# Split seams and levels taken earlier, joined lag sums, and part of the own convolution moved to ScalarE and GpSimd

## The diff under test

Of the own convolution, channel tiles 0 to 2 are no longer summed on VectorE: ScalarE writes three scaled copies of the projection for each (9 operations), and GpSimd adds them in three operations of 384 elements. The preparation of the third block's weights on GpSimd (`prep3`, L787 to L819) moves from ahead of `w_heads` to between the second and third layernorm. The product of z moves to another bank, off the wait for the own taps. The products of B and C for the past are made as rows of 224 in four products, copied, and turned in two transposes, in place of two sets of eight products. The seam is cut into two halves of 256 channels, each over all earlier tokens. Two levels come earlier in TensorE's and VectorE's lists. In the expert block `x1` is added by a product with the identity in PSUM, and the layernorm reads PSUM. In the attention block v is laid out for all ten pairs of batches, so that VectorE multiplies once for each half and sums both halves at once; the lag counts take three operations with one wait less; some warm-up products are left out.

```diff
-WARM_START, WARM_GATE, WARM_NORM, WARM_MASK, WARM_ROUTE, WARM_VALUES, WARM_HEADS = (11, 2, 2, 2), (2, 1), 8, 2, 6, 4, (3, 3)
+WARM_START, WARM_GATE, WARM_NORM, WARM_MASK, WARM_ROUTE, WARM_VALUES, WARM_HEADS = (11, 2, 2, 2), (2, 1), 8, 2, 6, (2, 4), (1, 2)
...
-            pe.wait_ge(in_z, 16)
-            pe.wait_ge(hT_own_ready, B)
-            pe.wait_ge(own_taps, HALO * MX)
-            for kd in range(KD):
-                mm = pe.matmul(PS[:, 5, :], hT_own[:, kd, :], w_z[:, kd, :], start=(kd == 0), stop=(kd == KD - 1))
-            mm.then_inc(z_ps, 1)
-            past_channels(5)
-
-            def past_products(pair):
-
-                pe.wait_ge(xc_ready, pair * (MZ + 1) + 1)
-                if pair:
-                    pe.wait_ge(cb_past_sb, C)
-                else:
-                    pe.wait_ge(cb_own_sb, 1)
-                for b in range(2 * pair, 2 * pair + 2):
-                    for c in range(C):
-                        mm = pe.matmul(past_psum(c, b), xc[:, MB, b, c * P:c * P + ROWS[c]],
-                                       xc_own[:, MC, b * OWN:(b + 1) * OWN], start=True, stop=True)
+            def past_products():
+
+                pe.wait_ge(xc_ready, MZ + 2)
+                pe.wait_ge(cb_own_sb, 1)
+                for b in range(B):
+                    mm = pe.matmul(PS[b * OWN:(b + 1) * OWN, 3, 0:PAST], xc_own[:, MC, b * OWN:(b + 1) * OWN],
+                                   xc[:, MB, b, :], start=True, stop=True)
+                mm.then_inc(cb_rows_ps, 1)
+
+            def past_products_turned():
+
+                pe.wait_ge(cb_rows_sb, 1)
+                for c in range(C):
+                    mm = pe.transpose(past_psum(c), cb_rows[:, c * P:c * P + ROWS[c]], ident[:, :])
                 mm.then_inc(cb_past_ps, 1)
             def level(lv):
                 pe.wait_ge(cbm_ready, 1)
-                if lv == 0:
+                if lv == 1:
                     pe.wait_ge(term_ready, 1)
-                if lv == 1:
...
+            def seam(g):
+
+                pe.wait_ge(past_taps[HALO], len(UNITS) - 2 + g)
+                pe.wait_ge(past_src_ready, past_units(len(UNITS) - 2 + 2 * g))
+                pe.wait_ge(cb_past_sb, C)
...
                     for b in range(B):
-                        mm = pe.matmul(PS[b * OWN:(b + 1) * OWN, bank, 0:tiles * P], cb_past[0:ROWS[c], c * B + b, :],
-                                       past_src[0:ROWS[c], b // 2, c, b % 2, first_tile * P:(first_tile + tiles) * P],
+                        mm = pe.matmul(PS[b * OWN:(b + 1) * OWN, SEAM_BANKS[g], 0:HALF_HID], cb_past[0:ROWS[c], c * B + b, :],
+                                       past_src[0:ROWS[c], b // 2, c, b % 2, g * HALF_HID:(g + 1) * HALF_HID],
...
+            pe.wait_ge(in_z, 16)
+            pe.wait_ge(hT_own_ready, B)
+            pe.wait_ge(ex_sb, 1)
+            for kd in range(KD):
+                mm = pe.matmul(PS[:, Z_BANK, :], hT_own[:, kd, :], w_z[:, kd, :], start=(kd == 0), stop=(kd == KD - 1))
+            mm.then_inc(z_ps, 1)
             pe.wait_ge(xc_own_ready, 2)
             for m in range(MZ):
                 mm = pe.transpose(PS[:, 4, m * P:(m + 1) * P], xc_own[:, m, :], ident[:, :])
             mm.then_inc(xs_own_ps, 1)
             pe.wait_ge(ex_sb, 2)
             pe.matmul(PS[:, 3, H:H + P], xc_own[:, MB, :], xc_own[:, MC, :], start=True, stop=True).then_inc(cb_own_ps, 1)
+            past_channels(5)
             past_by_token(1)
             past_channels(6)
             past_by_token(2)
             past_by_token(3)
...
+            past_products()
             past_by_token(4)
             level(2)
             past_channels(9)
-            past_products(1)
+            past_products_turned()
             past_by_token(6)
+            level(0)
             past_by_token(7)
-            level(0)
+            level(1)
             past_by_token(8)
-            level(1)
             past_by_token(9)
-            pe.wait_ge(term_ready, 2)
-            pe.wait_ge(cb_past_sb, 2 * C)
-            seam(past_units(len(UNITS)) - 1, SEAM_BANKS[0], 0, MZ - 1)
-            seam(past_units(len(UNITS)), SEAM_BANKS[1], MZ - 1, 1)
+            seam(0)
+            seam(1)
             pe.wait_ge(past_taps[HALO], len(UNITS))
...
-            keep_warm(WARM_MASK)
+            pe.matmul(PS[:, X2_BANK, 0:D], ident[:, :], x1[:, :], start=True, stop=False)
             pe.wait_ge(in_experts, 16)
...
+                    mm = pe.matmul(PS[:, X2_BANK, 0:D], pm[:, e, m, :], experts_w[:, e, m, :],
+                                   start=False, stop=(m == KD - 1 and e == E - 1))
...
                 keep_warm(WARM_HEADS[kd])
...
+            def own_scaled(tap):
+                for m in range(3):
+                    act.activation(by_batch(own_part[:, tap - 1, m, :]), own_psum(m)[:, :, HALO - tap:HALO - tap + OWN],
+                                   ACT.Identity, scale=conv_w[:, m, HALO - tap:TAPS - tap]).then_inc(own_parts, 1)
+
             own_first_tap(0)
+            own_scaled(1)
             own_first_tap(1)
+            own_scaled(2)
             def unit_silu(n):
                 m, pair = UNITS[n]
...
+            for group in range(2):
+                act.wait_ge(*((own_taps, 3 * HALO) if group else (own_mixed, HALO)))
+                mine = xc_own[:, 3 * group:3 * group + 3, :]
+                act.activation(mine, mine, ACT.Silu).then_inc(xc_own_ready, 1)
+            first_tap(4)
             act.wait_ge(w_past_ps, 1)
...
-            for group in range(2):
-                act.wait_ge(own_taps, 3 * HALO * (group + 1))
-                mine = xc_own[:, 3 * group:3 * group + 3, :]
-                act.activation(mine, mine, ACT.Silu).then_inc(xc_own_ready, 1)
...
                        .then_inc(cb_past_sb, 1)
-            unit_silu(0)
-            unit_silu(1)
             act.wait_ge(z_ps, 1)
-            act.activation(z[:, :], PS[:, 5, :], ACT.Silu).then_inc(z_sb, 1)
-            first_tap(5)
+            act.activation(z[:, :], PS[:, Z_BANK, :], ACT.Silu).then_inc(z_sb, 1)
             act.wait_ge(xs_own_ps, 1)
             act.activation(xs_own[:, :], PS[:, 4, :], ACT.Copy).then_inc(xs_own_sb, 1)
             act.wait_ge(cb_own_ps, 1)
             act.activation(cb_own[:, :], PS[:, 3, H:H + P], ACT.Copy).then_inc(cb_own_sb, 1)
+            unit_silu(0)
+            unit_silu(1)
+            first_tap(5)
             unit_silu(2)
...
+            act.wait_ge(h3_ready, 1)
+            act.activation(x2[:, :], PS[:, X2_BANK, 0:D], ACT.Copy).then_inc(x2_ready, 1)
             act.wait_ge(pr_ps, 4)
-            act.activation(v[:, :, :], PS[:, 7, 0:DV].rearrange("p (k t) -> p k t", k=KD), ACT.Copy).then_inc(v_sb, 1)
+            for lag in range(B):
+                at, n = PAIR_AT[lag] * OWN, (B - lag) * OWN
+                act.activation(v[:, :, at:at + n], PS[:, 7, 0:DV].rearrange("p (k t) -> p k t", k=KD)[:, :, 0:n], ACT.Copy)\
+                   .then_inc(v_sb, 1)
...
-            pool.wait_ge(in_w3, 16)
-            pool.wait_ge(in_rows, 16)
...
-            ins.then_inc(w3_ready, 1)
-
-
-            pool.wait_ge(w_exp, 1)
-            pool.tensor_tensor(w_heads[:, :, 0:PAST], w_heads[:, :, 0:PAST], dt_heads[:, :, 0:PAST], ALU.mult)\
-                .then_inc(w_heads_ready, 1)
...
+            def own_mix(tap):
+
+                pool.wait_ge(own_tap3, 3)
+                pool.wait_ge(own_parts, 3 * tap)
+                if tap > 1:
+                    pool.wait_ge(own_mixed, tap - 1)
+                pool.tensor_tensor(xc_own[:, 0:3, :], xc_own[:, 0:3, :], own_part[:, tap - 1, :, :], ALU.add)\
+                    .then_inc(own_mixed, 1)
+
+            own_mix(1)
+            own_mix(2)
+            pool.wait_ge(w_exp, 1)
+            pool.tensor_tensor(w_heads[:, :, 0:PAST], w_heads[:, :, 0:PAST], dt_heads[:, :, 0:PAST], ALU.mult)\
+                .then_inc(w_heads_ready, 1)
+            own_mix(3)
+
...
@@ -876,6 +875,39 @@
             pool.tensor_tensor(rms[:, :], ms[:, 0:1], mhalf[:, 0:1], ALU.pow).then_inc(rms_ready, 1)
             pool.wait_ge(ln2, 3)
             pool.tensor_tensor(rs2[:, :], ve2[:, :], mhalf[:, 0:1], ALU.pow).then_inc(rs2_ready, 1)
+            pool.wait_ge(in_w3, 16)
+            pool.wait_ge(in_rows, 16)
...
+                                         ALU.subtract)
+            ins.then_inc(w3_ready, 1)
             pool.wait_ge(ln3, 3)
             pool.tensor_tensor(rs3[:, :], ve3[:, :], mhalf[:, 0:1], ALU.pow).then_inc(rs3_ready, 1)
...
                 dve.tensor_tensor_scan(dta_from[:, i, 0:PAST][:, ::-1], one_col[:, :].broadcast_to([P, PAST]),
                                        dta_heads[:, i, 0:PAST][:, ::-1], 0.0, ALU.mult, ALU.add).then_inc(scanned, 1)
-            own_tap(0, 2)
-            own_tap(0, 3)
             for tap in range(1, TAPS):
-                own_tap(1, tap)
+                own_tap(tap)
...
                               ALU.mult).then_inc(term_ready, 1)
             weigh_past(6)
```

(125 more changed lines are left out.)

102 lines of the change are left out of this document (34 added, 68 removed).

## What the kernel has to compute

```python
x = x + ssm(layernorm(x));  x = x + experts(layernorm(x), token_ids, ctx);  x = x + routed_attention(layernorm(x))

# ssm: HID 512, 64 heads of 8, state 128
zxbcdt = x @ W_in.T                                   # z 512 | xBC 768 | dt 64
xBC = silu(causal_conv(xBC, conv_w))                  # 4 taps over the tokens
dt = softplus(dt_raw + dt_bias); A = -exp(A_log); cum = cumsum(dt * A)
y = (C_i . B_j) * exp(cum_i - cum_j) * dt_j applied to xs_j, for j <= i, plus D * xs
yz = y * silu(z)
out = (yz * rsqrt(mean(yz * yz) + EPS) * norm_w) @ W_out.T
# experts: expert e of a token by its id; y = (silu(h @ W_e.T) * (h @ W_e.T)) @ W_e.T, W_e = ctx[e]
# attention: two-tap conv + silu over the batch axis (its sequence, length 4); q, k, v, g projections; rotary;
#   per-head argmax route from v . router_w; q scaled by score / count of the route so far;
#   o = (q k^T on equal routes, causal) v; per-head layernorm of o; out = (silu(g) * o) @ Wout
```

## Baseline

| what | measured |
|---|---|
| time, median of 3 runs | 85.2 us (85.11 to 85.32) |
| the profiled execution: its own time / its span | 85.04 us / 83.2 us |
| spans of the 8 cores | 82.8 to 83.2 us |
| granted TensorE clock of the cores | 0.994 to 1.0 of full speed |
| TensorE busy | 74.5 us (89%) |
| VectorE busy | 57.9 us (70%) |
| ScalarE busy | 36.4 us (44%) |
| GpSimd busy | 36.2 us (44%) |
| longest shares of the chain that ended last | TensorE 46%, VectorE 14%, GpSimd 13%, DMA 10% |
| GpSimd idle before `rs` L880, waiting for VectorE | 10.3 us |
| three own first taps on ScalarE (L635) | 0.87 us |
| VectorE, the multiplies of `pv` (L1152) and its sums (L1158) of one half | 1.24 us from 75.50 us |

### Profiler output for the unedited kernel

One profiled execution on the slowest core, in us unless ns is written; L12 is line 12 of the kernel. 1 busy time (PEld: TensorE's weight loads), 2 busy tenths in 40 slices (PEclk: granted clock), 3 DMA queues, 4 the chain that ended last, 5 costly groups with the idle time before them and its releaser, 6 DMA issues.

```text
span 83.2 us, 1467 instructions; the slowest of 8 cores (82.8 to 83.2 us)
## 1 busy us (share of the span) xinstructions
PE 74.5 (89%) x528; PEld 55.5 (67%) x528; DVE 57.9 (70%) x157; ACT 36.4 (44%) x88; POOL 36.2 (44%) x59
## 2 busy tenths in 40 slices
PE   3978899999994999999999999986999969989970
PEld 3977777494561466675764447875998959976830
DVE  1256699699999959999999767056263545977530
ACT  6026559394882898755364404300110014372520
POOL 2001102198989849999999972220000020500300
PEclk9999999999999999999999999999999999999999
DMA  0969999999971000000000000000000000000001
GB/s 8 189 185 306 289 289 312 311 335 348 333 285 45 12 0 0 0 0 0 0 0 0 0 0 4 8 0 0 0 0 0 0 0 0 8 0 0 0 0 63
DMA packets 3463, 6.93 MB, mean 83 GB/s; under 512 B 512, under 2 KB 1664, under 8 KB 3328
## 3 DMA queue, kind: packets, MB, share of 16 engines
q1 hardware_dynamic: 3456, 6.84, 26.8%
HBM read 6.71 MB, written 0.13 MB: 82 GB/s over the span
## 4 chain that ended last, share of the span: by engine, by line
PE 46%; DVE 14%; POOL 13%; DMA 10%; SPq 7%; issue 4%; ACT 1%; DVEq 0%; ACTq 0%; POOLq 0%
DMA rows<-in_packed 10%; PE PS L374 9%; SPq L258 7%; PE PS L540 5%; PE PS L343 4%; PE PS L546 4%; PE PS L454 4%; POOL v_half L803 4%; PE PS L470 4%; PE PS L524 2%; PE PS L479 2%; DVE xc L948 2%; PE PS L425 2%; PE PS L438 2%; POOL v_part L792 2%
## 5 line engine op out<-in xcount | busy, mean ns | idle before, releaser
L948 DVE SCALAR_TENSOR_TENSOR xc<-PS,small,xc 128x446 f32<-128x446 f32 (+2 forms) x30 | 19.2, 672 | 1.4 <-ACT xc L601 1.1
L343 PE MATMUL PS<-before_own 128*128 128x128 f32 x116 | 17.1, 297 | 1.3 <-DVE before_own L896 1.3
L343 PEld LDWEIGHTS PS<-before_own 128*128 128x128 f32 x116 | 16.0, 211 | 1.7 <-DVE before_own L896 1.3
L374 PE MATMUL PS<-hT,w_x 128*128 128x448 f32 x32 | 13.6, 548 | 0.0
L374 PEld LDWEIGHTS PS<-hT,w_x 128*128 128x128 f32 x32 | 5.6, 190 | 4.1 <-issue 3.9
L655 ACT ACTIVATE xc<-xc 128x448 f32<-128x448 f32 x10 | 5.6, 582 | 6.0 <-DVE xc L948 6.0
L601 ACT ACTIVATE xc<-PS,small 128x448 f32<-128x448 f32 x10 | 6.3, 627 | 0.7 <-PE PS L374 0.6
L856 POOL TENSOR_TENSOR src<-xsd,ex_slot 128x512 f32<-128x512 f32 x6 | 6.3, 1086 | 0.0
L783 POOL COPY hT_own<-hT 128x64 f32<-128x64 f32 x4 | 0.9, 237 | 12.1 <-ACT hT L614 12.1
L1000 DVE TENSOR_TENSOR past_src<-PS,w_past 128x512 f32<-128x512 f32 x8 | 5.4, 680 | 0.3 <-PE PS L470 0.3
L454 PE MATMUL PS<-src,cbm 128*128 128x512 f32 x12 | 5.5, 592 | 0.0
(11 more groups left out here) (167 smaller groups left out, 140.9 us busy)
## 6 DMA issues: line engine op xcount, KB each, us to landing
x_all<-in_packed SPq DMA_DIRECT2D x4, 256.0 KB, 5.2
experts_w<-in_packed SPq DMA_DIRECT2D x1, 1024.0 KB, 12.2
w_x<-in_packed SPq DMA_DIRECT2D x1, 512.0 KB, 7.3
w_z<-in_packed SPq DMA_DIRECT2D x1, 512.0 KB, 8.5
w_out_sb<-in_packed SPq DMA_DIRECT2D x1, 512.0 KB, 10.4
w_qk<-in_packed SPq DMA_DIRECT2D x1, 512.0 KB, 11.7
cb_m<-in_packed SPq DMA_DIRECT2D x1, 448.0 KB, 9.3
rows<-in_packed SPq DMA_DIRECT2D x1, 288.0 KB, 8.7
```

The lines of the kernel that those rows point to most:

```text
L343: pe.matmul(PS[:, WARM_BANK, 0:P], before_own[:, :], before_own[:, :], start=True, stop=True)
L374: mm = pe.matmul(unit_psum(n), w_x[:, M_AT[m], kd, :], hT[:, kd, 2 * pair:2 * pair + 2, 0:PAST], start=(kd == 0), stop=(kd == KD - 1))
L948: dve.scalar_tensor_tensor(mine[:, :, tap:], unit_psum(n)[:, :, 0:PAST - tap], conv_w[:, m, HALO - tap:TAPS - tap], mine[:, :, tap:], ALU. ...
```

## Measured

New time over old: 0.9919, so faster.

The changed kernel takes 84.5 us (median of 6 runs, 84.31 to 84.78) beside 85.23 us before; the ratio is 0.9919, 95% interval 0.9898 to 0.9941. It is faster by 0.8%, 0.7 us, a third of the 2.1 us forecast, and outside the range of 82.1 to 84.3 us. One of the six executions of the kernel before took 91.19 us and is left out of the ratio. The profiled execution took 84.51 us.

What follows compares the result with a forecast made beforehand. Between 16 and 50 us three engines passing each other work were taken to bound it, none with more than small gaps, then two short chains. 1.3 + 0.5 + 0.3 = 2.1 us off 85.2 gave 83.1 us, 82.1 to 84.3 in 8 of 10 cases.

Steps and rivals of the forecast that it cites:

- The state-space block: Between 16 and 50 us and the chain there: TensorE's closed gap and a lighter VectorE make it 1.3 us less.
- the expert block: Behind the state-space block: the add of 0.44 us, with its handover, leaves the chain, 0.5 us.
- the attention block: Fewer lag counts, joined sums and fewer warm-up products give 0.3 us together.
- The gap on TensorE: State-space block: without the preparation, `w_heads` waits for its exponential, and TensorE's 1.22 us gap closes.
- ScalarE and the own convolution: VectorE loses nine taps, 2.4 us; ScalarE gains 2.6 us of copies; VectorE earns 0.3 us and waits longer.
- VectorE from the first weighing on: State-space block: VectorE is then the denser engine; earlier levels remove its 0.97 us wait at 48.33.
- A few tenths more: State-space block: waiting on VectorE that earlier levels remove beyond the 0.97 us wait.
- The add taken off VectorE: Behind the state-space block: the 0.44 us add and its handover leave the chain, 0.5 us; the moved preparation just fits.
- the first term: The saving forecast for the state-space block, 1.3 us.
- in the second: The 0.5 us forecast for the add leaving the chain behind the state-space block.
- in the third: The 0.3 us forecast for lag counts, joined sums and warm-up products, with two multiplies ending before the first square.
- The strong case against: ScalarE's copies delay silus and first taps over 1 us, preparation holds the third layernorm: 85.8 us; slower by over 0.3%: 0.07.

Runs made afterwards that it cites:

- mended order: Changed kernel with GpSimd's own sums ahead of the masks, first taps of units 4 and 5 and unit 5's TensorE product earlier; 83.71 us, ratio 0.9848 to before.

## Review

### Why the prediction was wrong

The direction was right, the time was not: 83.1 us (82.1 to 84.3) was forecast, 84.5 us measured, from 85.23 us before. The main cause of the measured gain is that two level products stand earlier in TensorE's and VectorE's lists, so that VectorE no longer stands 0.97 us for the last one. With this alone undone, the kernel took 85.27 us, as the kernel before on the same chip (ratio 1.0004, interval 0.9982 to 1.0027). All other parts together earned nothing, because what they saved was given back elsewhere. That the levels alone, without the other parts, would have given the gain is not shown.

The forecast was a sum of three terms, and all three were too large. The state-space block was to earn 1.3 us and earned 0.80; the expert block 0.5, and it became 0.12 us longer; the attention block 0.3, and it became 0.02 us longer. That makes 0.66 us by the traces, beside the 0.73 us of the times. All differences in this section are counted on each core from the start of its absolute values, ahead of everything that was changed.

- The gap on TensorE. The forecast was that `w_heads` is no longer held up by the weight preparation. Right: its turning starts 1.02 us earlier.
- ScalarE and the own convolution. The forecast was that the first tap of unit 5 comes at nearly its old time, because ScalarE has to do nine copies more, and that VectorE still earns 0.3 us. The first half was right (VectorE takes it up at 31.29 us beside 31.26 on the slowest cores), of the 0.3 us only 0.11 were there. Nine own taps, 2.4 us, left VectorE, and its waits for two first taps rose from 0.91 to 3.23 us. The forecast looked at the wait for unit 5 only. It did not see a second one for unit 4: GpSimd's own sums stood behind masks that wait for a load until 18.96 us, the third sum ended at 26.69, and ScalarE's silu and the tap behind it waited for that. With the own convolution put back on VectorE alone, `yz` and the last add ended 0.55 us earlier than in the changed kernel. So this part, in the order it was given, cost time. The order was enough to cost that much: with GpSimd's sums ahead of the masks alone, the last add came 0.55 us earlier too; with that, the two first taps, two silus and one TensorE product moved forward, 1.09 us earlier, at a ratio of 0.985 to before (0.9789 to 0.9906). Whether that order with the own convolution left on VectorE would do as well was not run: with it back on VectorE the one wait left for a first tap was 0.74 us, so by an estimate it could.
- VectorE from the first weighing on. That it is the denser engine there and that the levels remove 0.97 us was right; putting them back made `yz` 0.87 us later. "A few tenths more" of waiting went too: VectorE's waits up to the end of `yz` fell from 2.0 to 0.60 us. But one VectorE operation of 64 elements (`coef`), running beside GpSimd's products, took 1.20 instead of 0.57 us, and of the stretch only 0.69 us were earned. A shorter `coef` need not give this back: in the mended order it took 0.52 us, and VectorE waited 1.5 us in the same stretch, 0.85 of it for GpSimd's last own sum. The half seams cost what they save, as forecast: from the last weighing's end to the end of `yz` 2.19 us, 2.16 before.
- The add taken off VectorE. 0.5 us was forecast, and the add had started 0.46 us ahead of the statistics, which now follow the expert products at once. But `h2` ahead of it grew from 0.41 to 0.69 us, as the moved preparation begins on GpSimd at that moment, and the `pm` products grew from 1.69 to 2.48 us beside it, which made the expert products 0.12 us later. With the preparation held until `h2` is done, `h2` took 0.41 again and the last add came 0.40 us earlier. The forecast asked only whether the preparation fits in GpSimd's idle time (it does, and ends 1.94 us before the third layernorm's `rs`), not what it does to VectorE meanwhile. Also the third layernorm's product took 0.54 instead of 0.41 us, reading PSUM.
- The attention block. 0.3 us was forecast; from the route to the last add it measured nothing. The lag counts did save 0.29 us, but `score` took 0.43 instead of 0.28, and with the joined sums the first square starts 2.03 instead of 1.33 us after `pv`. Behind the squares 0.54 us came back, so the joined sums and the fewer warm-up products together ended 0.16 us behind (the last product of `og` is 0.66 us ahead, `pv` was 0.82). No run undid a part of this block, so its shares are read from the traces alone.

The steps that failed, then: in the first term, a saving on VectorE was reckoned net of one wait read from the trace before, and not followed through the lists of ScalarE and GpSimd to the next one; in the second, the moved preparation was put at no cost to VectorE, and it cost 0.40 us; in the third, the later first square was named and priced too low: it starts 0.70 us further behind `pv`. The strong case against, that ScalarE's queue delays TensorE and VectorE by over 1 us and the preparation outlasts its gap, did not happen: the queue was late by nearly as much as VectorE had gained.

On moving work between these engines, the Trainium skill (Perfetto Trace Analysis, section Optimizing Scalar/DVE Operations) says that handing VectorE's work to ScalarE or GpSimd may make sense if VectorE is saturated, and warns that GpSimd shares an SBUF read port with it. The traces agree with both: VectorE was not saturated at that place, where it stood 0.91 us for ScalarE before and 3.23 after; and a sum moved to GpSimd lengthened VectorE's scans from 1.19 to 1.90 us when it was put beside them.

### What to carry to other kernels

Before work is moved off an engine, look at what ended its last wait. If that is the engine that is to take the work, or one that feeds it, the saving can turn into a longer wait, as it did here (2.4 us saved, 2.3 us more waiting); then look at the order of the receiver's list too. Put work that waits for a late load behind work that others wait for. And an engine's idle time is not free if work in it slows the engine on the path: here it was worth 0.40 us to start the filler behind the short operation that everyone waits for.

### What the runs showed of the hardware

A small VectorE operation on SBUF can wait for the end of a whole GpSimd instruction. GpSimd's `src` products stand in a row, as this line of the timeline of the changed kernel shows (three instructions in 3.15 us, each 1.07 long at a pitch of 1.04):

```profile
36.86 3.15 POOL L855 TENSOR_TENSOR src<-xsd,ex_slot 128x512 f32<-128x512 f32 x3
```

From it the first ends at 37.94 us and the second at 38.97; `coef`, started at 37.85 while the first was still running, ends at 39.05, behind the second. Before, the `src` product running when `coef` began ended at 38.46 and `coef` at 38.54; with the order mended (core 1), 37.01 and 37.09. In all three `coef` ends 0.08 us after the end of a GpSimd instruction, and its own length is 0.57, 1.20 or 0.52 us by where it falls, the same on all 8 cores within 0.02 us. In the first case it is not the instruction that ran when `coef` began, but the next. `h2` (0.69 beside 0.41) and the scans (1.90 beside 1.19, with a GpSimd sum at the same time) lengthen too, and so do the `pm` products (2.48 beside 1.69), while `hm`, which reads one operand from PSUM, keeps its 1.42 us beside GpSimd's preparation.

The Trainium skill (SBUF — State Buffer, section Who interferes with whom) says that a VectorE instruction with two SBUF inputs contends with a GpSimd instruction that reads SBUF, and calls the port pair that the two share an exclusive lock. The traces agree for `coef`, with its end 0.08 us behind the end of a GpSimd instruction in three kernels.

The layernorm's product of 128x256 took 0.54 us reading PSUM, 0.41 reading SBUF.
